# Slot attention with a mixture of experts: mean squares of the slots from turned slots on ScalarE

### What is the reference?

```python
slots = layernorm(x)                                   # per token, eps 1e-5
k_proj = rmsnorm(ctx, input_norm_w) @ Wk.T             # v_proj likewise
for _ in range(3):
    sn = slots * rsqrt(mean(slots * slots, -1) + 1e-6) * slot_norm_w
    scores = einsum('bkd,bmd->bkm', sn @ Wq.T, k_proj) * 128 ** -0.5
    attn = softmax(scores, axis=-2)                    # over the 512 slots
    attn = attn / (sum(attn, -1) + 1e-6)
    slots = gru_cell(attn @ v_proj, slots, ...)
x = x + slots
x = x + shared_ffn(layernorm(x)) + top2_of_8_experts(layernorm(x))
```

### Which lines change?

In bodies 0 to 8 TensorE turns the slots of step k+3 (four 128x128 transposes into the bank SMALL) after its last product. In bodies 1 to 9 ScalarE squares them from there in four instructions of 128x128 that each sum along the row into one column of `mean_sq`; GpSimd then adds eps and takes the power. The square of the untransposed slots, the products against ones and VectorE's scaling go. For the first four slots, which are the output of the layer norm, the mean square is var / (var + 1e-5), so VectorE computes the argument from the variance (`first_argument`), and GpSimd its power (`first_factors`).

```diff
+ # GpSimd
-                if on(-2, STEPS - 3):
-                    pool.wait_ge(rms_arg, k + 3)
-                    if on(0, STEPS - 3):
-                        pool.wait_ge(rms_spread, k + 2)
-                    nc.gpsimd.tensor_tensor(rms[:], stat[:], powers[:], ALU.pow).then_inc(rms_ready, 1)
                 if on(0, STEPS - 3):
                     low_half(k + 2, (b + 2) % B)
+                if on(1, STEPS - 3):
+                    pool.wait_ge(sq_ready, k)
+                    nc.gpsimd.tensor_tensor(stat[:], mean_sq[:], rms_eps[:], ALU.add).then_inc(rms_arg, 1)
+                    pool.wait_ge(rms_arg, k)
+                    pool.wait_ge(rms_spread, k + 2)
+                    nc.gpsimd.tensor_tensor(rms[:], stat[:], powers[:], ALU.pow).then_inc(rms_ready, 1)
+
+            def first_factors(s):
+                pool.wait_ge(first_ready, 3 * (s + 1))
+                if s:
+                    pool.wait_ge(rms_spread, s)
+                nc.gpsimd.tensor_tensor(rms[:], first_arg[:, s, :], powers[:], ALU.pow).then_inc(rms_ready, 1)
...
             variance_to_rstd(0, 0)
+            first_factors(0)
             variance_to_rstd(1, 1)
             low_half(0, 0)
-            body(-2, (-2) % B, -2)
...
+ # ScalarE
-            def square(s, b, lo):
-                ...
-                nc.scalar.activation(sq[:, b % 2, :], h_t[:, b, :], ACT.Square).then_inc(sq_ready, 1)
+            def mean_squares(n):
+                act.wait_ge(slots_turned, n)
+                for j in range(NT):
+                    last = nc.scalar.activation(sq[:, j * P:(j + 1) * P], SMALL[:, j * P:(j + 1) * P], ACT.Square, scale=float(D) ** -0.5,
+                                                accum_out=mean_sq[:, j:j + 1])
+                last.then_inc(sq_ready, 1)
...
                 if on(-2, STEPS - 3) and lo != -1:
-                    high_half((b + 2) % B)
+                    high_half((b + 2) % B, lo + 3 if lo is not None and lo < 1 else None)
+                if on(1, STEPS - 3):
+                    mean_squares(k)
                 fill()
                 if on(1, STEPS - 1):
                     candidate(k - 1, (b - 1) % 2)
...
-                if on(0, STEPS - 4):
-                    square(k + 3, (b + 3) % B, None if lo is None else lo + 3)
...
+ # VectorE
+            def first_argument(n, slot):
+                dve.wait_ge(ln_var, n + 1)
+                nc.vector.reciprocal(first_inv[:], var_e[:, slot, :]).then_inc(first_ready, 1)
+                nc.vector.scalar_tensor_tensor(first_sum[:], var_e[:, slot, :], RMS_EPS, mv[:, slot, :, 1],
+                                               ALU.mult, ALU.add).then_inc(first_ready, 1)
+                dve.wait_ge(first_ready, 3 * n + 2)
+                nc.vector.tensor_tensor(first_arg[:, n, :], first_sum[:], first_inv[:], ALU.mult).then_inc(first_ready, 1)
...
-                if on(-2, STEPS - 3):
-                    dve.wait_ge(sq_summed, k + 3)
-                    nc.vector.tensor_scalar(stat[:], SMALL[:, 0:NT], 1.0 / D, RMS_EPS,
-                                            ALU.mult, ALU.add).then_inc(rms_arg, 1)
...
+ # TensorE
                     hidden(ZB, 1, b, False)
-                if on(-2, STEPS - 3):
-                    pe.wait_ge(sq_ready, k + 3)
-                    for j in range(NT):
-                        last = nc.tensor.matmul(SMALL[:, j:j + 1], sq[:, b % 2, j * P:(j + 1) * P], ones[:],
-                                                start=True, stop=True)
-                    last.then_inc(sq_summed, 1)
...
                     context(XNB, 2, True).then_inc(xn_done, 1)
+                if on(0, STEPS - 4):
+                    if on(1, STEPS - 4):
+                        pe.wait_ge(h_ready, k)
+                        pe.wait_ge(sq_ready, k)
+                    n = (b + 3) % B
+                    for j in range(NT):
+                        last = nc.tensor.transpose(SMALL[:, j * P:(j + 1) * P], h_t[:, n, j * P:(j + 1) * P], ident[:])
+                    last.then_inc(slots_turned, 1)
```

More of the change, by code:

```diff
@@ L129, in slot_attention_moe_kernel @@
         in_lo = sb("in_lo", [P, B * S], f32r)
-        sq = work[:, 0:2, :]
+        sq = work[:, 0, :]
+        first_inv = sb("first_inv", [P, NT])
+        first_sum = sb("first_sum", [P, NT])
+        first_arg = sb("first_arg", [P, B - 1, NT])
+        rms_eps = sb("rms_eps", [P, NT])
+        mean_sq = sb("mean_sq", [P, NT])
         stat = sb("stat", [P, NT])
@@ L204, in slot_attention_moe_kernel @@
             "ln_stats ln_mv ln_var ln_rstd ln_scaled ln_turned ln_copied")
-        sq_ready, hi_ready, lo_ready, sq_summed, rms_arg, rms_ready, attn_summed = sems(
-            "sq_ready hi_ready lo_ready sq_summed rms_arg rms_ready attn_summed")
+        slots_turned, sq_ready, hi_ready, lo_ready, rms_arg, rms_ready, attn_summed = sems(
+            "slots_turned sq_ready hi_ready lo_ready rms_arg rms_ready attn_summed")
+        first_ready = sem("first_ready")
         sum_ready, rms_spread, sum_spread = sems("sum_ready rms_spread sum_spread")
@@ L265, in _ @@
             nc.gpsimd.memset(attn_hi.bitcast(fp32), 0.0).then_inc(pads_zeroed, 1)
-            pool.wait_ge(powers_ready, 1)
+            pool.wait_ge(powers_ready, 2)
             def variance_to_rstd(n, slot):
@@ L288, in body @@
                                             ALU.subtract).then_inc(w_lo_ready, 1)
-                if on(-2, STEPS - 3):
-                    pool.wait_ge(rms_arg, k + 3)
-                    if on(0, STEPS - 3):
-                        pool.wait_ge(rms_spread, k + 2)
-                    nc.gpsimd.tensor_tensor(rms[:], stat[:], powers[:], ALU.pow).then_inc(rms_ready, 1)
                 if on(0, STEPS - 3):
                     low_half(k + 2, (b + 2) % B)
+                if on(1, STEPS - 3):
[9 more added lines that the diff above has]
+                nc.gpsimd.tensor_tensor(rms[:], first_arg[:, s, :], powers[:], ALU.pow).then_inc(rms_ready, 1)
             variance_to_rstd(0, 0)
+            first_factors(0)
             variance_to_rstd(1, 1)
             low_half(0, 0)
-            body(-2, (-2) % B, -2)
             pool.wait_ge(ctx_mean, 1)
             nc.gpsimd.tensor_tensor(ctx_rms[:], ctx_ms[:], powers[0:M, 0:B], ALU.pow).then_inc(ctx_rstd, 1)
+            first_factors(1)
+            low_half(1, 1)
             variance_to_rstd(2, 0)
-            low_half(1, 1)
-            body(-1, (-1) % B, -1)
             nc.gpsimd.memset(attn_lo.bitcast(fp32), 0.0).then_inc(pads_zeroed, 1)
             variance_to_rstd(3, 1)
+            first_factors(2)
             body(0, 0, 0)
@@ L361, in first_slots, with high_half @@
                 nc.scalar.activation(h_t[:, b, :], bank[6 + b % 2][:], ACT.Copy).then_inc(ln_copied, 1)
-            def square(s, b, lo):
[L365 to L368, removed]
-                nc.scalar.activation(sq[:, b % 2, :], h_t[:, b, :], ACT.Square).then_inc(sq_ready, 1)
-            def high_half(b):
+            def mean_squares(n):
[4 more added lines that the diff above has]
+                last.then_inc(sq_ready, 1)
+            def high_half(b, copied=None):
+                if copied is not None:
+                    act.wait_ge(ln_copied, copied)
                 nc.scalar.activation(in_hi[:, b * S:(b + 1) * S], h_t[:, b, :], ACT.Copy).then_inc(hi_ready, 1)
@@ L441, in first_values @@
                 first_slots(2)
-                square(2, 2, 2)
             act.wait_ge(keyw_done, 1)
@@ L447, in _ @@
             first_slots(0)
-            square(0, 0, 0)
             body(-2, (-2) % B, -2, context_sums)
             first_slots(1)
-            square(1, 1, 1)
-            high_half(1)
+            high_half(1, 2)
             act.wait_ge(ctx_rstd, 1)
@@ L459, in _ @@
             body(0, 0, 0, lambda: first_slots(3))
+            act.wait_ge(ln_copied, B)
             with act.Fori(1, LAST - B + 2, B) as i:
@@ L540, in _ @@
             nc.vector.memset(powers[:], -0.5).then_inc(powers_ready, 1)
+            nc.vector.memset(rms_eps[:], RMS_EPS).then_inc(powers_ready, 1)
             nc.vector.memset(rsum[64:PAD, :], SUM_EPS).then_inc(eps_row_set, 1)
@@ L569, in layer_norm_factors @@
                 variance_plus_eps(n, slot)
+                first_argument(n, slot)
             def normalise(n, slot, b, turned):
@@ L1067, in body @@
                     context(XNB, 2, True).then_inc(xn_done, 1)
-            pe.wait_ge(ones_ready, 1)
+                if on(0, STEPS - 4):
[6 more added lines that the diff above has]
+                    last.then_inc(slots_turned, 1)
             def value_weights():
@@ L1077, in third_values @@
             def third_values():
+                pe.wait_ge(ln_copied, 2)
                 project_values(2)
```

### What did one profiled run look like?

The page is one execution under the profiler, slowest core; times in us unless marked ns, Lnnn a source line. Parts: engine busy times, 40 slices in busy tenths (PEclk is TensorE's granted clock), DMA queues, the critical chain, the costliest instruction groups (busy, mean ns, idle before and its releaser), DMA issues.

```text
span 246.0 us, 3881 instructions
## 1 busy us (share of the span) xinstructions
PE 232.2 (94%) x1168; PEld 183.6 (75%) x1168; DVE 198.8 (81%) x448; ACT 168.1 (68%) x310; POOL 109.1 (44%) x95
## 2 busy tenths in 40 slices
PE   6898899999999999999887999999999999999993
PEld 4677688888888888777555887788667886778871
DVE  7578667778787787998999997979989799785561
ACT  4774578777687776767767456776667776687760
POOL 5546343535534456022257630546424554345640
PEclk9999999999999999999999799999999999999999
DMA  6960000000000000000000000010000100001001
GB/s 175 325 176 4 0 0 4 0 0 0 0 0 0 0 3 3 0 0 0 3 0 0 0 1 4 0 43 0 3 0 0 43 0 0 0 1 44 3 0 43
DMA packets 7934, 5.39 MB, mean 22 GB/s; under 512 B 435, under 2 KB 7407, under 8 KB 7919
## 3 DMA queue, kind: packets, MB, share of 16 engines
q1 hardware_dynamic: 6687, 4.62, 6.6%
q10 hardware_dynamic: 1232, 0.59, 1.0%
HBM read 4.16 MB, written 1.05 MB: 21 GB/s over the span
## 4 chain that ended last, share of the span: by engine, by line
PE 47%; issue 19%; DVE 18%; POOL 10%; ACT 4%; POOLq 0%; DVEq 0%; ACTq 0%
PE bank L932 11%; PE bank L933 10%; PE bank L934 10%; POOL g_lo L334 8%; PE bank L984 4%; DVE work L915 4%; PE bank L1032 4%; PE bank L1017 3%; DVE xn_tok L576 2%; POOL ln_r L271 2%; ACT g_hi L496 1%; DVE zd L624 1%; PE bank L940 1%; DVE g_lo L842 1%; ACT work L520 1%
## 5 line engine op out<-in xcount | busy, mean ns | idle before, releaser
L334 POOL TENSOR_TENSOR g_lo<-work,g_hi 128x512 fp32r<-128x512 f32 x40 | 52.5, 1317 | 66.8 <-ACT g_hi L496 66.6
L496 ACT ACTIVATE g_hi<-work 128x512 fp32r<-128x512 f32 x72 | 45.3, 629 | 24.7 <-DVE work L915 24.0
L915 DVE TENSOR_TENSOR work<-work,bank 128x512 f32<-128x512 f32 x64 | 43.4, 681 | 12.8 <-ACT work L520 12.0
L520 ACT ACTIVATE work<-bank 128x512 f32<-128x512 f32 x72 | 42.0, 587 | 8.1 <-PE bank L934 7.9
L932 PE MATMUL bank<-g_lo,w_hi 128*128 128x512 f32 x72 | 30.3, 421 | 3.6 <-POOL g_lo L334 1.4
L932 PE MATMUL bank<-in_lo,w_hi 128*128 128x512 f32 (+1 forms) x72 | 30.0, 416 | 0.0
L934 PE MATMUL bank<-in_hi,w_hi 128*128 128x512 f32 (+1 forms) x72 | 28.9, 401 | 0.0
L933 PE MATMUL bank<-in_hi,w_lo 128*128 128x512 f32 (+1 forms) x72 | 28.8, 400 | 0.0
L934 PE MATMUL bank<-g_hi,w_hi 128*128 128x512 f32 x72 | 28.7, 398 | 0.0
L933 PE MATMUL bank<-g_hi,w_lo 128*128 128x512 f32 x72 | 28.7, 398 | 0.0
L842 DVE TENSOR_TENSOR g_lo<-work,g_hi 128x512 fp32r<-128x512 f32 x32 | 22.4, 700 | 3.7 <-ACT g_hi L496 3.4
(11 more groups left out here) (148 smaller groups left out, 543.2 us busy)
## 6 DMA issues: line engine op xcount, KB each, us to landing
x_tok<-in_x_dram SPq DMA_DIRECT2D x4, 256.0 KB, 5.0
w_ffn<-in_L_ffn_Wu_dram SPq DMA_DIRECT2D x1, 1024.0 KB, 7.7
out_dram<-h_t SPq DMA_DIRECT2D x4, 256.0 KB, 2.3
w_ffn<-in_L_ffn_W_dram SPq DMA_DIRECT2D x2, 128.0 KB, 6.6
gru_nat<-in_L_xattn_gru_wih_dram ACTq DMA_DIRECT2D x1, 192.0 KB, 4.2
gru_nat<-in_L_xattn_gru_whh_dram ACTq DMA_DIRECT2D x1, 192.0 KB, 4.6
ctx_tok<-in_ctx_dram SPq DMA_DIRECT2D x1, 154.0 KB
wk_nat<-in_L_xattn_Wk_dram ACTq DMA_DIRECT2D x1, 64.0 KB, 3.2
```

Of the source, the lines that this page charges most:

```text
L334: nc.gpsimd.tensor_tensor(g_lo[:, f % HLR, :], gc[:, f % GR, :], g_hi[:, f % HLR, :].bitcast(fp32), ALU.subtract).then_inc(g_lo_ready, 1)
L496: nc.scalar.activation(g_hi[:, f % HLR, :], src[:, f % GR, :], ACT.Copy).then_inc(g_hi_ready, 1)
L520: nc.scalar.activation(g[:, f % GR, :], UP[f % UPR][:], ACT.Gelu).then_inc(gelu_done, 1)
L915: nc.vector.tensor_tensor(gc[:, f % GR, :], g[:, f % GR, :], CB[e % 2][:], ALU.mult).then_inc(scaled, 1)
```

### How fast was the old version?

| what | value |
|---|---|
| median of the timed runs | 247.69 us |
| the profiled execution, own time / span in the trace | 247.77 us / 246.0 us |
| mean granted TensorE clock | 0.993 |
| PE busy | 232.2 us, 94%, 1168 instructions |
| DVE busy | 198.8 us, 81%, 448 |
| ACT busy | 168.1 us, 68%, 310 |
| POOL busy | 109.1 us, 44%, 95 |
| chain that ended last, by engine | PE 47%, issue 19%, DVE 18%, POOL 10%, ACT 4% |

### Faster or slower?

Change in run time: -0.71%.

The changed kernel takes 246.69 us (median of 20 runs, 245.92 to 247.82), the kernel before beside it 248.17 us (20 runs, 247.20 to 252.34). The ratio is 0.9929, with a 95% interval of 0.9905 to 0.9954: 0.7% faster. The profiled execution took 246.69 us, its span is 244.9 us, against 246.0 before.

What follows compares the result with a forecast made beforehand. TensorE's gapless passes looked like the bound in the rounds, with a second loop through the factors nearly as long. From 247.7 us, less 1.0 (rounds) and 1.5 (start-up), it forecast about 245.3 us, range 242.8 to 249.2.

Steps and rivals of the forecast that it cites:

- TensorE looks like the bound, but a loop of latencies is nearly as long: Rounds: TensorE alone would save 0.45 us a body; the nearly as long loop through the factors lets 0.2 through.
- ScalarE's added squares eat 0.1 us of each body's gain: Before the candidate's tanh: four squares, about 1.2 us, exceed 0.89 idle; 0.3 is pushed on, leaving about 0.1 gain.
- Nine bodies alike, 0.1 us each: Rounds: each of nine bodies was to take 0.1 us less, 1 us in all.
- The strongest way to the other side: Longer factor chain: eps addition on GpSimd costing a power makes factors 0.6 us late per body; 251 us. Over 1% slower: 0.18.
- The start-up gives 1.5 us: Start-up: VectorE's 1.84 us wait before scaling keys and a ScalarE square go, three small operations per batch come; 1.5 us gained.

### Why the prediction came out as it did

The forecast was 245.3 us (242.8 to 249.2), with terms of 1.0 us for the rounds and 1.5 for the start-up; the kernel takes 246.69 us, with 248.17 beside it, a gain of 1.5. Direction and range held, in part by luck. By the stages of the profiled executions the rounds gave 1.69 us and the start-up 0.78, together the 2.5 that were forecast, because one term was too small and the other too large by the same amount. What the sum did not have is a loss of 1.81 us in the body between the two.

**Main cause of the gain.** In the rounds the steady body went from 7.53 to 7.21 us, and over bodies 1 to 9 this gives 1.69 us. It comes from TensorE's queue: ahead of the sums of the exponentials the eight short passes against ones went and the four turns of the slots came, which makes that stretch of the queue 0.45 us shorter (3.55 to 3.10 us). With two idle passes (0.46 us) put back there, and all else left changed, the body took 7.51 to 7.56 us again and the kernel 248.83 us. With the rounds' part of the change alone the kernel took 246.60 us, beside a kernel before of 249.25; with the start-up part alone 249.03 us, a ratio of 1.002 to the kernel before whose interval holds 1. The few executions at the highest mean clocks (0.998 and above) say the same: most of the kernel before took about 247.3 us there, the one with the start-up part alone 247.01, the one with the rounds' part alone 245.54.

**TensorE looks like the bound, but a loop of latencies is nearly as long: right, with its room sized too small.** The prediction had TensorE save 0.45 us a body, which is what it saved, and the loop let only 0.2 of it through. It took these 0.2 us from the end of the reciprocal to the first weight load of the sums, 0.24 us apart. But the load runs ahead of its product: before, the first product began 0.23 us behind the load and so 0.46 behind the reciprocal. In the changed kernel reciprocal and products are 0.05 us apart (80.96, 81.01). The sums then take 0.1 us longer to reach the next product, and 0.32 a body is left.

**ScalarE's added squares eat 0.1 us of each body's gain: wrong.** The four squares from PSUM went at 0.25 us pitch, 1.0 us in all instead of 1.2, and the idle time of 0.89 us ahead of the tanh of the candidate took them: the tanh began 0.05 us behind its input, 0.03 before. The whole 0.32 came through.

**Nine bodies alike, 0.1 us each: wrong.** Six gained 0.32 us and the last 0.16, and bodies 1 and 5 lost 0.2 each, for the power on GpSimd took 1.50 us instead of 1.01 in the first body of each loop pass, and the spread of the factors came about as late. With GpSimd's loop written out both bodies took 7.2 us and bodies 1 to 9 together 1.07 us less (245.51 us for the kernel).

**The strongest way to the other side had the right place and the wrong price.** It feared that the longer chain of the factors, with an eps added on GpSimd, would come about 0.6 us late in every body. The factors did become nearly last, ready as TensorE came to spread them. But the added eps cost 0.20 us, not the 1.1 of a power, so this bit only where the power itself was late.

**The start-up gives 1.5 us: this is the step that failed.** It was sized from VectorE's idle time of 1.84 us ahead of the scaling of the keys, as if all of a wait that goes were won. The keys were indeed scaled 1.63 us earlier, but the spread of the first factors, their copy and VectorE's use of them came only 0.82 us earlier, and 0.78 us was left at the next copy. What held them was TensorE's queue, from which only the eight short passes against ones and a short wait ahead of them had gone: the turns of the gate weights behind them began 1.0 us earlier (11.46 against 12.48), of which 0.1 was there already ahead of these passes, and 0.2 went again up to the spread. On VectorE, meanwhile, the subtraction that makes the keys' low half now ran beside GpSimd's own subtraction and took 1.44 us instead of 0.48. The Trainium skill's GPSIMD Engine Reference, section Specifications, has GpSimd's SBUF interface shared with VectorE, in contention with instructions of two SBUF inputs; the trace agrees, as this subtraction has two and tripled, and that of the attention weights went from 0.67 to 1.68 us in body 0 in the same company. The slow subtraction is not what made the term small: TensorE's first scores ended at 13.93 and VectorE took them up at 14.06, so at its old length it would have won about 0.1 us more there. This is an estimate from the traces, and no run tried it.

**A term was missing: the clock in the body after it.** Body 0 grew from 9.40 to 11.21 us in the profiled execution, more than the start-up had won. The granted clock was half from 28.8 to about 32.3 us, and passes started 0.43 us apart instead of 0.23. With four idle passes on TensorE in place of the old ones, in the call ahead of body 0 and in body 0, body 0 took 9.64 us at the full clock with VectorE's subtraction still slow, so about 1.6 us of its growth is the clock and 0.25 the rest. The two levels are those of the Trainium skill's page TensorE: Matmul & The Clock Gate, section What's actually happening, 1.2 and 2.4 GHz; the granted clock of 0.52 in that stretch agrees. The profile of the kernel before had its low stretch too, behind the rounds, where it cost about 0.4 us. So the two single profiles differ in where the low clock fell. The changed kernel with the idle passes had it behind the rounds too, and its span of 243.8 us is 2.2 less than the 246.0 of the kernel before. That the change itself causes the low clock is not shown: the same stretch came in body 0 with the start-up's old passes in place, and the kernel before shows mean clocks from 0.999 (247.3 us) down to 0.976 (250.9 us) over its executions. All 20 of the changed kernel lay between 0.981 and 0.993. With the four idle passes in both places, three of six executions lay at 0.997 or above and took 245.15 to 245.65 us.

### What carries over to other kernels?

Where one engine issues without a gap, look for the wait that would come last if it were faster, and measure the room to the start of its product, not to its weight load, which ran 0.23 us ahead here. Work moved to a side engine takes the slack of its whole chain: afterwards one slower instance of a small instruction, here a power at a loop's start, costs time in the body. A wait that goes is worth no more than the next engine's queue allows: follow both engines to the point where they meet, take the later one, and price each piece by what then runs beside it.

### What did the runs show of the hardware?

- An addition of 128x4 on GpSimd took 0.20 us, a power of the same shape 1.01 us. In the first body of a loop pass the power took 1.49 to 1.50 us and began about 0.1 us later; written out it took 1.01 everywhere in bodies 1 to 9. What in the loop's start slows it was not tried.
- VectorE's subtraction of two SBUF tensors took 1.44 us instead of 0.48 (128x308) and 1.68 instead of 0.67 (77x512) while GpSimd subtracted 128x512 tensors; GpSimd's own took 1.38 to 1.47 us against 1.27 to 1.33.
- ScalarE's square of 128x128 from PSUM with a row sum had a pitch of 0.25 us, the same from SBUF on 77 rows 0.29 us.
- One kernel's executions come in steps of the mean granted clock: the kernel before took about 247.3 us at 0.999, 247.7 at 0.993, 249.3 at 0.986 and 250.9 at 0.979. Its profile at 0.993 has one low stretch, and the profiles at 0.985 and 0.986 of other runs have two. What a stretch costs depends on its place: about 1.6 us in body 0, 0.4 behind the rounds. A single profile shows one such draw, and differences below 2 us between two profiles need the stages told apart.
